# Fewer dummy matmuls at the start, one load moved ahead of a weight block, and new orders and banks in a four-layer graph kernel

**Profiler page.** The page is one execution under the profiler, slowest core; times in us unless marked ns, Lnnn a source line. Parts: engine busy times, 40 slices in busy tenths (PEclk is TensorE's granted clock), DMA queues, the critical chain, the costliest instruction groups (busy, mean ns, idle before and its releaser), DMA issues.

```text
span 149.9 us, 3245 instructions; the slowest of 8 cores (149.3 to 149.9 us)
## 1 busy us (share of the span) xinstructions
PE 145.2 (97%) x896; PEld 129.3 (86%) x896; DVE 106.3 (71%) x430; ACT 98.0 (65%) x234; POOL 59.3 (40%) x121
## 2 busy tenths in 40 slices
PE   7999999999999999999999999999999999989992
PEld 7999888988988878888999998888888898989891
DVE  1547677486418828390888969978789989999872
ACT  3366697494968474677657856775947677388820
POOL 3220210456317403869051080392722955335120
PEclk9999999999999999999999999999999999999999
DMA  5899976000000000000000000000000002002344
GB/s 94 217 278 286 296 134 206 5 4 0 0 0 2 2 0 4 0 0 2 0 0 4 2 0 4 0 0 0 0 0 2 7 2 70 0 0 77 131 149 140
DMA packets 6253, 7.94 MB, mean 53 GB/s; under 512 B 726, under 2 KB 4188, under 8 KB 6236
## 3 DMA queue, kind: packets, MB, share of 16 engines
q1 hardware_dynamic: 6092, 7.62, 18.0%
q10 hardware_dynamic: 144, 0.13, 0.3%
HBM read 5.65 MB, written 2.10 MB: 52 GB/s over the span
## 4 chain that ended last, share of the span: by engine, by line
PE 93%; DVE 3%; issue 1%; ACT 0%; POOL 0%; DVEq 0%; ACTq 0%; POOLq 0%
PE banks L848 44%; PE banks L866 8%; PE banks L808 6%; PE banks L1014 6%; PE banks L855 5%; PE banks L860 5%; PE banks L996 5%; PE banks L976 5%; PE banks L969 5%; PE banks L930 2%; PE banks L954 1%; DVE xs L710 1%; DVE gcn_sum L744 1%; PE banks L839 1%; PE banks L818 1%
## 5 line engine op out<-in xcount | busy, mean ns | idle before, releaser
L410 POOL TENSOR_TENSOR rstd<-var_eps,minus_half 128x2 f32<-128x2 f32 (+1 forms) x35 | 24.4, 700 | 67.5 <-DVE var_eps L672 67.5
L484 ACT ACTIVATE h_of<-xs,shift,rstd 128x256 f32<-128x256 f32 x48 | 26.4, 597 | 16.7 <-DVE shift L677 16.0
L661 DVE BATCH_NORM_STATS2 stats<-xs 128x6 f32<-128x256 f32 x64 | 23.7, 415 | 6.3 <-DMA xs<-in_x 6.3
L710 DVE SCALAR_TENSOR_TENSOR xs<-banks,xs 128x512 f32<-128x512 f32 x16 | 11.0, 686 | 13.5 <-issue 7.4
L848 PE MATMUL banks<-wts_hi,h2t_hi 128*128 128x512 f32 x32 | 13.0, 406 | 0.0
L848 PE MATMUL banks<-wts_hi,h2t_lo 128*128 128x512 f32 x32 | 12.5, 391 | 0.0
L848 PE MATMUL banks<-wts_lo,h2t_hi 128*128 128x512 f32 x32 | 12.5, 390 | 0.0
L848 PE MATMUL banks<-wts_hi,agg_hi 128*128 128x256 f32 x40 | 11.9, 297 | 0.0
L1014 PE MATMUL banks<-wts,agg_f 128*128 128x256 f32 x48 | 11.4, 381 | 0.2 <-ACT agg_f L586 0.2
L848 PE MATMUL banks<-wts_hi,h0t_hi 128*128 128x512 f32 x28 | 11.5, 411 | 0.0
L848 PE MATMUL banks<-wts_hi,agg_lo 128*128 128x256 f32 x40 | 11.3, 282 | 0.0
(11 more groups left out here) (116 smaller groups left out, 398.1 us busy)
## 6 DMA issues: line engine op xcount, KB each, us to landing
xs<-in_x SPq DMA_DIRECT2D x7, 256.0 KB, 7.7
wts<-in_w SPq DMA_DIRECT2D x7, 256.0 KB, 7.6
out<-xs SPq DMA_DIRECT2D x7, 256.0 KB, 2.3
adj_sb<-in_adj SPq DMA_DIRECT2D x8, 128.0 KB, 6.9
xs<-in_x SPq DMA_DIRECT2D x2, 128.0 KB, 2.5
wv_t_sb<-in_wv_t SPq DMA_DIRECT2D x1, 256.0 KB, 5.3
w_att_t_sb<-in_w_att_t SPq DMA_DIRECT2D x1, 256.0 KB, 9.3
gcn_bias_row<-in_b_gcn SPq DMA_DIRECT2D x1, 128.0 KB, 9.5
```

Source lines behind the costliest of these rows:

```text
L410: pool.tensor_tensor(rstd[:, s, p, lo:hi], var_eps[:, s, p, lo:hi], minus_half[:, 0:hi - lo], ALU.pow)\
L484: last = act.activation(h_of[s][:, p % RING, b, :], xs[:, p, b, :], ACT.Relu, bias=shift[:, s, p, b:b + 1], scale=scale[:, p, b:b + 1])
L661: last = dve.bn_stats(stats[:, max(s - 1, 0), p, b, :], xs[:, p, b, :])
L710: dve.scalar_tensor_tensor(out=xs[:, p, lo:hi, :], in0=change, scalar=0.0, in1=xs[:, p, lo:hi, :], op0=ALU.max, op1=ALU.add).then_inc(done ...
```

**Timings so far.**

| what | value |
|---|---|
| time, median of 3 runs (lowest to highest) | 152.21 us (151.51 to 152.35) |
| profiled execution, span of the slowest core (of all cores) | 149.9 us (149.3 to 149.9) |
| TensorE busy | 145.2 us, 97%, 896 matmuls |
| VectorE, ScalarE, GpSimd busy | 106.3, 98.0, 59.3 us |
| chain that ended last | TensorE 93%, VectorE 3%, issue 1% |
| share of that chain on the dummies' line (L808) | 6% |
| L808: 54 matmul instructions | 10.0 us |
| DMA, six slices from 3.75 us on (3.75 us each) | 217, 278, 286, 296, 134, 206 GB/s |

**Task.**

```python
# x: (128 graphs, 128 nodes, 256), adj: (128, 128, 128), all float32
h = relu(layernorm(x)); x = x + L0(h, adj)   # attention transition T; relu(h W0 + T h W1 + T T h W2 + biases)
h = relu(layernorm(x)); x = x + L1(h, adj)   # relu([h, mean-aggregated h] W^T)
h = relu(layernorm(x)); x = x + L2(h, adj)   # relu(An h W + bias), An normalised adjacency
h = relu(layernorm(x)); x = x + L3(h, adj)   # tanh/leaky/exp attention times adj, A @ h @ w
```

**Patch.** Dummies: 13 instead of 27, with 10 ahead of the first turn (16 before) and 3 ahead of `score`. `sconst` runs between the turns of the two graphs of pair 0. The load of x of pair 2 comes ahead of the first block of W1|W0; W2 becomes the last block of `w` and is loaded ahead of `wv_t`; `small` is loaded ahead of both. Whole (unsplit) aggregates of the last three pairs are kept in weight blocks that are no longer read instead of in tiles of their own. The first `w10` has a semaphore of its own, so that `w10` of pair 1 can come ahead of its second half. All timetables and banks are new.

```diff
-W2, W10, WL1, WGCN, WATT = 0, 1, 3, 5, 6
+W10, WL1, WGCN, WATT, W2 = 0, 2, 4, 5, 6
 SP_ORDER = {
-    "ldx": [(0, 1), 2, 8, 17, 18, 19, 20, 28],
-    "ldwv": [3],
-    "ldsm": [4],
-    "ldw": [5, 6, 7, 9, 21, 25, 26],
-    "lda": [10, 11, 12, 14, 15, 16, 23, 27],
-    "ldbk": [13],
+    "ldx": [(0, 1), 2, 6, 13, 15, 16, 19, 24],
+    "ldwv": [5],
+    "ldsm": [3],
+    "ldw": [9, 12, 14, 18, 22, 25, 4],
+    "lda": [8, 10, 11, 21, 23, 26, 27, 28],
+    "ldbk": [7],
...
 PE_ORDER = {
-    "turn0": [(0, 1), 3, 14, 15, 29, 30, 55, 63],
-    "score": [2],
-    "sconst": [4],
-    "w2": [5, 6, 18, 19, 33, 34, 66, 72],
-    "w10": [7, 11, 24, 25, 41, 50, 83, 88],
-    "s0row": [8, 9, 22, 23, 38, 42, 75, 76],
-    "w10c": [10],
+    "turn0": [(0, 2), 4, 13, 17, 24, 28, 56, 65],
+    "score": [3],
+    "sconst": [1],
+    "w2": [5, 6, 19, 22, 30, 35, 69, 73],
+    "w10": [8, 10, 23, 27, 38, 52, 81, 89],
+    "s0row": [7, 9, 21, 25, 34, 39, 72, 80],
+    "w10c": [12],
...
-WARM_UPS = {('turn0', 0): 16, ('turn0', 1): 2, ('score', 0): 4, ('turn0', 2): 2, ('w2', 0): 3}
+WARM_UPS = {('turn0', 0): 10, ('score', 0): 3}
...
-        agg_f32 = sb("agg_f32", [P, len(WHOLE_GCN) + len(WHOLE_ATT), chunks, G, P]) if WHOLE_GCN or WHOLE_ATT else None
-
         def whole(s, p):
-            return agg_f32[:, WHOLE_GCN.index(p) if s == 3 else len(WHOLE_GCN) + WHOLE_ATT.index(p)]
+
+            return wts[:, W10 + (s - 3) * RING + p % RING, :].rearrange("p (c b n) -> p c b n", c=chunks, b=G)
...
+        def wait_hw10(engine, p, hi):
+
+            if p == 0:
+                wait(engine, "hw10_first_ps", hi)
+            if p > 0:
+                wait(engine, "hw10_ps", G * (p - 1) + hi)
```

More of the change, by code:

```diff
@@ L24 @@
 BLOCKS = 7
-W2, W10, WL1, WGCN, WATT = 0, 1, 3, 5, 6
-DVE_SPLITS = 7
+W10, WL1, WGCN, WATT, W2 = 0, 2, 4, 5, 6
 SP_ORDER = {
-    "ldx": [(0, 1), 2, 8, 17, 18, 19, 20, 28],
-    "ldwv": [3],
-    "ldsm": [4],
-    "ldw": [5, 6, 7, 9, 21, 25, 26],
-    "lda": [10, 11, 12, 14, 15, 16, 23, 27],
-    "ldbk": [13],
-    "ldwa": [22],
-    "ldgb": [24],
+    "ldx": [(0, 1), 2, 6, 13, 15, 16, 19, 24],
[4 more added lines that the diff above has]
+    "ldbk": [7],
+    "ldwa": [17],
+    "ldgb": [20],
     "out": [29, 30, 31, 32, 33, 34, 35],
@@ L62 @@
+    "score": [3],
+    "sconst": [1],
[4 rows of a table added]
+    "trT": [11, 14, 26, 31, 41, 53, 75, 87],
+    "tin": [15, 16, 29, 33, 45, 55, 83, 90],
+    "tout": [18, 20, 32, 37, 50, 58, 86, 92],
+    "amT": [40, 44, 47, 63, 66, 71, 77, 105],
[4 rows of a table added]
+    "wgcn": [67, 76, 82, 91, 98, 110, 114, (118, 122)],
+    "late": [54],
+    "s4row": [85, 93, 102, 108, 115, 123, 125, (129, 132)],
+    "agg4": [94, 103, 111, 117, 121, 127, 130, (133, 135)],
+    "watt": [113, 119, 124, 126, 128, 131, 134, (136, 137)],
 }
 ACT_ORDER = {
-    "h0": [(0, 1), 4, 20, 23, 34, 39, 72, 81],
@@ L66 @@
-    "h0hi": [(2, 3), 8, 25, 27, 44, 45, 78, 89],
-    "whi": [(5, 6), 9, 10, 54, 58, 59, 62],
+    "h0": [(0, 1), 5, 22, 25, 36, 42, 60, 87],
+    "h0hi": [(2, 4), 8, 27, 30, 39, 45, 78, 89],
+    "whi": [9, 13, 18, 52, 81, 82, (3, 6)],
     "uhi": [7],
-    "bhi": [11],
[4 rows of a table removed]
[L74 to L88, removed]
+    "bhi": [12],
[4 rows of a table added]
@@ new lines @@
+    "trans": [20, 24, 38, 44, 58, 69, 101, 113],
+    "trt": [23, 26, 40, 48, 62, 74, 105, 116],
+    "inner": [28, 29, 46, 51, 67, 76, 112, 121],
+    "amt": [61, 68, 71, 86, 91, 95, 106, 141],
+    "h2": [50, 59, 70, 75, 79, 109, 123, 130],
+    "h2hi": [55, 63, 73, 83, 84, 117, 126, 133],
+    "hwagg": [65, 72, 80, 90, 103, 131, 134, 142],
+    "h3": [77, 92, 102, 111, 122, 139, 146, (150, 155)],
+    "a3hi": [85, 99, 104, 119, 128, 143, 148, (152, 159)],
+    "later": [88],
+    "h4": [108, 118, 129, 136, 147, 157, 160, (168, 173)],
@@ L89 @@
+    "th": [114, 124, 135, 144, 153, 161, 165, (170, 175)],
+    "lth": [115, 127, 137, 145, 154, 162, 166, (171, 176)],
+    "e4": [120, 132, 138, 149, 156, 163, 167, (172, 177)],
+    "a4hi": [125, 140, 151, 158, 164, 169, 174, (178, 179)],
     "outl": [180],
@@ L92 @@
 DVE_ORDER = {
[5 rows of a table removed]
[L98 to L106, removed]
[12 rows of a table removed]
-    "gpre": [146, 148, 165, 171, 199, 235, 245, (246, 255)],
[10 rows of a table removed]
[5 rows of a table added]
+    "wlo_d": [23, 25, 56, 84, 130, 174, (14, 16)],
+    "ulo": [17],
@@ L130 @@
+    "consts": [12],
+    "deg": [18, 27, 37, 54, 58, 68, 81, 111],
+    "blo": [24],
+    "degmax": [19, 41, 49, 57, 74, 83, 87, 125],
+    "att": [26, 36, 59, 72, 86, 97, 141, 162],
+    "rdeg": [47, 52, 53, 63, 92, 105, 139, 179],
+    "rrow": [31, 38, 62, 75, 89, 98, 146, 167],
[12 rows of a table added]
+    "gpre": [133, 151, 166, 186, 203, 230, 243, (249, 263)],
[10 rows of a table added]
 }
 POOL_ORDER = {
-    "rstd0": [(0, 1), 2, 4, 5, 6, 10, 19, 30],
-    "awsum": [3],
[4 rows of a table removed]
-    "self": [15, 16, 26, 45, 47, 59, 68, 69],
-    "gt": [21, 22, 46, 53, 62, 65, 81, 84],
@@ L141 @@
-    "rstd3": [31, 37, 48, 52, 61, 77, 85, (87, 93)],
-    "gscale": [35, 40, 54, 55, 63, 78, 86, (88, 95)],
-    "resc": [42, 44, 49, 50, 66, 67, 90, 94],
[3 rows of a table removed]
+    "rstd0": [(0, 1), 3, 5, 6, 11, 12, 17, 33],
+    "awsum": [2],
[4 rows of a table added]
+    "self": [7, 24, 34, 40, 53, 65, 72, 76],
+    "gt": [31, 32, 42, 55, 56, 75, 87, 88],
+    "rstd3": [26, 28, 45, 59, 67, 81, 85, (89, 93)],
+    "gscale": [27, 38, 46, 61, 68, 82, 86, (90, 94)],
+    "resc": [14, 29, 35, 47, 54, 57, 63, 73],
[3 rows of a table added]
 }
 BANK = {
-    "score": [2],
@@ L151 @@
-    "sconst": [1],
-    "late": [4],
[3 rows of a table removed]
-    "trT": [0, 1, 5, 6, 1, 1, 6, 6],
-    "w10": [(2, 3), (4, 5), (2, 3), (0, 1), (6, 7), (4, 5), (4, 5), (2, 3)],
-    "amT": [4, 2, 0, 1, 3, 7, 5, 7],
[3 rows of a table removed]
[L162 to L165, removed]
+    "score": [1],
+    "sconst": [2],
+    "late": [0],
[3 rows of a table added]
+    "trT": [6, 1, 7, 6, 2, 1, 3, 5],
+    "w10": [(2, 3), (4, 5), (2, 3), (0, 1), (6, 7), (4, 5), (6, 7), (0, 1)],
@@ L166 @@
+    "amT": [3, 2, 3, 6, 7, 3, 5, 5],
[3 rows of a table added]
+    "wgcn": [0, 7, 2, 2, 6, 6, 0, (7, 2)],
+    "s4row": [0, 4, 1, 3, 2, 4, 4, (2, 4)],
+    "agg4": [7, 7, 5, 6, 3, 2, 1, (5, 7)],
+    "watt": [(1, 7), (1, 0), (0, 1), (6, 5), (0, 3), (2, 6), (3, 0), (4, 1)],
 }
-WARM_UPS = {('turn0', 0): 16, ('turn0', 1): 2, ('score', 0): 4, ('turn0', 2): 2, ('w2', 0): 3}
+WARM_UPS = {('turn0', 0): 10, ('score', 0): 3}
 WARM_BANK = 7
@@ L211, in graph_layers @@
         wts = sb("wts", [P, BLOCKS, width])
-        wts_hi = sb("wts_hi", [P, BLOCKS, width], F32R)
-        wts_lo = sb("wts_lo", [P, BLOCKS, width], F32R)
+        wts_hi = sb("wts_hi", [P, W2, width], F32R)
+        wts_lo = sb("wts_lo", [P, W2, width], F32R)
         w2u_hi = sb("w2u_hi", [P, chunks, feat + 2], F32R)
@@ L323, in graph_layers @@
             "h0t_ps", "h0t_hi", "h0t_lo", "s0_ps", "s0", "s0_row", "z0", "e0", "alpha0", "rrow0", "trans",
-            "trans_t_ps", "trans_t", "hw2_ps", "hw2", "hw10_ps", "inner_ps", "inner", "outer_ps", "x1",
+            "trans_t_ps", "trans_t", "hw2_ps", "hw2", "hw10_ps", "hw10_first_ps", "inner_ps", "inner", "outer_ps", "x1",
             "deg", "deg_max", "rdeg", "deg_1", "dh", "gcn_rescale", "adj_mean", "self_mean", "adj_mean_t_ps",
@@ L401, in per_row @@
                 return v.unsqueeze(2).to_broadcast([P, v.shape[1], P])
[L403 to L406, removed]
             def inv_std(s, p, lo, hi):
@@ L462, in sc4 @@
                 pool.tensor_tensor(scale4[:, p, lo:hi], rrow4[:, p, lo:hi], deg[:, p, lo:hi], ALU.mult).then_inc(done["scale4"], hi - lo)
-            steps = {"wlo": wlo, "awsum": awsum, "gscale": gscale, "deg1": deg1, "dh": dh_, "am": am,
+            steps = {"awsum": awsum, "gscale": gscale, "deg1": deg1, "dh": dh_, "am": am,
                      "self": selfm, "resc": resc, "gt": gt, "al4": al4, "sc4": sc4}
@@ L468, in _ @@
                     inv_std(int(step[-1]), p, lo, hi)
-                elif step == "wlo":
-                    wlo(p + DVE_SPLITS)
                 else:
@@ L515, in h0hi @@
                 wait(act, "hw2_ps", G * (p - RING) + hi)
-                wait(act, "hw10_ps", G * (p - RING) + hi)
+                wait_hw10(act, p - RING, hi)
                 if p - RING < SCORES_LATER:
@@ L585, in agg_hi_copy @@
                 if is_whole(s, p):
+                    if is_whole(s, p - RING):
+                        wait(act, f"res{s}_ps", G * (p - RING) + hi)
                     act.copy(whole(s, p)[:, :, lo:hi, :], by_chunk(f"agg{s}", p, lo, hi)).then_inc(done[f"agg{s}_hi"], hi - lo)
@@ L683, in h0lo @@
                 wait(dve, "hw2_ps", G * (p - RING) + hi)
-                wait(dve, "hw10_ps", G * (p - RING) + hi)
+                wait_hw10(dve, p - RING, hi)
                 if p - RING < SCORES_LATER:
@@ L935, in w10_part @@
                 if chunk == chunks - 1:
```

(8 more changed lines are left out.)

**Effect.** The kernel now needs 0.7% more time.

The kernel became slower: 153.39 us (median of 20 runs, 152.0 to 154.98) against 152.29 us (20 runs, 151.42 to 152.88). The ratio is 1.007, 95% interval 1.0044 to 1.0095. Some executions of a program on all 8 cores show one die behind the other at a lower clock, and the ratios leave those out, which keeps 15 of the 20 of the changed kernel.

A forecast was written before the change was run, and what follows sets the result against it. TensorE was taken as the bound, busy 145.2 of 149.9 us. From 152.2 us, 1.75 gained by the earlier first weight product and 0.7 given back by the clock made 151.2 us, range 149.9 to 152.9.

The forecast's parts named there:

- The first weight product starts at 10.6 to 11 us: Start of the kernel: the product begins at 10.6 to 11 us instead of 12.55, gaining 1.5 to 2 us.
- the score vectors, forecast for 8.5 us: Ahead of the first weight product: loading wv_t behind W2 holds the score to about 8.5 us.
- The clock gives back 0.7 us: Early TensorE work: 0.7 us taken off the gain, as real work at half speed gives back half its time.
- late rises on "some cores": Start of the kernel: with holes from 5.2 us on, some cores reach full speed later; priced within the 0.7 us.
- the first turn goes at 5.7 us instead of 7.56: Start of TensorE: with 10 dummies ahead instead of 16, the turn needing the first h goes at about 5.7 us.
- its end of the dummies at 5.2 us: Start of TensorE: the 10 dummies, at 0.209 us an instruction, end at 5.2 us.
- The array rises after 5 to 6.5 us of unbroken work: Start of TensorE: the array starts at half speed and rises after some 5 to 6.5 us of unbroken work.
- The strongest way to slower: Slowest core's start: half speed until about 16 us costs 2.7 us against 1.75 gained, giving 153.2; slower overall had 0.21.
- New orders and banks, 0.3 us either way: TensorE's gaps: the new orders may open or close small ones, 0.3 us either way.
- The weights W1|W0, loaded behind x of pair 2, stall nothing: W1|W0 lands later, but its product is wanted only near 14 us, so no stall is expected.

**Why the prediction missed.**

The forecast was 151.2 us (149.9 to 152.9), faster; the kernel took 153.39, slower by 0.7%. The main cause: with 10 instead of 16 dummies ahead of the first turn, TensorE runs at half speed during the first weight products (the 24 matmuls with W2 of the first two pairs, "the block" below) on part of the cores. On the slowest core the block took 4.96 us instead of 3.00 and ended at 17.70 us, against 15.55 us on the slowest core of the kernel before. Two runs show it from both sides: the old kernel with nothing changed but its 13 dummies took 154.03 us (ratio 1.013), and the new one with 16 dummies in front instead of 10 took 150.43 us (ratio 0.989).

- *The first weight product starts at 10.6 to 11 us, 1.5 to 2 us gained.* Right where the array was fast by then: it started at 10.34, 10.69 and 10.86 us on cores 0, 6 and 2 (the score vectors, forecast for 8.5 us, started at 8.42, 8.98 and 9.19, the later two after a wait for the load of `wv_t`), against 12.05 to 12.55 us before, and the two cores that stayed at full speed ended at 147.6 and 148.1 us against 149.3 to 149.9. Wrong for the core that counts: cores 3 and 4 started it at 12.07 and 12.74 us, since dummies, score and turns ahead of it ran at half speed too, and on core 4 the first h came 0.85 us late.
- *The clock gives back 0.7 us.* This is the term that was mis-sized, and it decided the direction. It stands for 1.4 us of real work at half speed; core 4 worked at half speed until 17.3 us. Core 4 ended the block 4.43 us after core 0 of the same execution: 2.03 us from the block itself (4.96 against 2.93), 0.85 from the later first h, which fewer dummies no longer hid, and the other 1.55 between the first turn and the block, where dummies, score and turns ran slow. The forecast allowed for late rises on "some cores" at a moderate price, but the time is that of the slowest of eight: over the 15 executions of the changed kernel in the ratio 89 of 120 core spans show a clock below 0.995, and in nine of the 15 the slowest core showed none, as core 4, which rose late. With 16 dummies in front and 3 behind no span of 32 was below 0.995, with all 27 in the new orders none of 80.
- *With six dummies fewer ahead of it, the first turn goes at 5.7 us instead of 7.56.* It went at 5.61 to 6.46 us. The step behind the wrong size lies here: the dummies were read as a delay of the turn by 1.9 us, and they also carried the array over its rise. The rows of before had it: 32 dummy instructions took 5.86 us on core 0 and 6.68 on core 4, where later ones take about 0.11 each. With 0.23 us for a slow one (20 took 4.64 us in the changed kernel, which makes the forecast's 0.209 a mixture, and its end of the dummies at 5.2 us really 5.7) the rise is estimated at 5.5 us on core 0 and 7.0 on core 4, while the 20 slow instructions of the changed kernel end by 5.7. The forecast named this and counted it as a small delay.
- *The array rises after 5 to 6.5 us of unbroken work.* It did so for the first dummies of before, and not in general: core 3 of the changed kernel worked without a pause from 6.20 to past 17.1 us, some 11 us, at half speed all the time. Why a rise that is missed at 5.7 us came only after 17 us on cores 3 and 4 stays open.
- *The strongest way to slower, 153.2 us by half speed until about 16 us on the slowest core.* That is what happened, until 17.3 us; slower had 21%. That it lay near the measured 153.39 is in part luck, as both its sums were small: against core 4 of before, 2.28 us were gained where the array was fast (the block ended at 13.27 us on core 0 instead of 15.55) and 4.43 lost where it was not, for 1.75 and 2.7 in the forecast.
- *New orders and banks, 0.3 us either way.* Right: from the end of the block to the end of the kernel the 16 core spans agree within 0.4 us, 134.2 to 134.4 before and 134.3 to 134.5 after.
- *The weights W1|W0, loaded behind x of pair 2, stall nothing.* Right: their product followed within 0.15 us of the block, and from there to the end no core took over 0.3 us more than before.

The Trainium skill, "TensorE: Matmul & The Clock Gate", Part 1, states that the array's default is the half-rate level, that activity releases it and idle time takes it back, and that the point of transition varies between runs. This case's traces agree: the 20 or 32 dummy instructions at the start took longer than at full speed on every core read, by an estimate from 0.23 us for a slow and 0.11 us for a fast one at least the first dozen slow; and the granted clock went to 0.50 and 0.54, about 1.2 of 2.4 GHz, after stretches of 5 us with TensorE busy 3.20 and 3.98 us. Core 3 of the changed kernel, at half speed through 11 us of unbroken work, shows that activity did not release the array every time. The same part says that for modelling the ramp costs less than 1% of a typical kernel's span. Here core 4 ended 4.6 us behind core 0, of which 3.58 us (2.4% of 147.6) lie in the slow block and the slow work ahead of it, so for a kernel whose slowest core counts, the measurement decides.

**What to carry to other kernels.**

Where warm-up work stands in front, ask first what state the engine is in when it ends, and keep the stretch unbroken until every core has risen: 16 dummies did it here, 10 did not, and what the six cost (cores at full speed ended at 147.6 and 148.1 us with 10, at 147.8 to 149.2 with 16) was repaid with 3.0 us on the slowest core. Price such a risk for the slowest core of the launch and not for the mean one. When a change rearranges everything, subtract the end of an early block from the span on each core: if the rest is constant, nothing behind that block needs an explanation. Here it was constant to 0.4 us where the spans differed by up to 4.6.

**What the runs showed that was not expected.**

- The clock can fall with only small holes before: on core 0 of the old kernel with 13 dummies the clock fell after TensorE had been idle about 1.8 us out of 5, with no single hole over 1.1 us; with 16 dummies in front, a core with holes of 0.96 and 0.37 us stayed at full speed. Why one and not the other was not tried further.
- The clock falls now and then in the kernel before too. Of its 13 runs beside the experiments, 8 had one core at a clock of 0.989 with a span of 150.6 to 151.0 us and took 152.42 to 152.75 us; the other 5 took 151.41 to 151.72 us. That accounts for its two levels. The new orders with the same 27 dummies had no such core in 10 runs, and their highest time was 151.88 us. That alone explains the ratio of 0.9971: their median of 151.74 us is 0.2 above the median of 151.53 of the other five.
- The granted clock read 1.00 on the two slowest cores, whose matmuls ran at half rate until 17 us. The duration of one instruction form (a 128x258 matmul took 0.42 or 0.28 us) told the level where that column did not.
